# A hybrid block on one core: shorter norms and a new order in the first block, one product per projection in time mixing, channel mixing's norm on another engine

## The edit

- First block: the layer norm is applied as (x - mean) * rstd, so the two steps that made the bias are gone. For both RMS norms a constant column is put beside the data, so that the sum of squares holds the epsilon, and a factor is moved into the step that applies the norm (or into the weights); one GpSimd step per norm is gone. The 22 identity products at the start become 13, and 13 more stand between the early steps. The lists of all four engines have a new order.
- Time mixing: before, each of the three projections was two products (weights times tm on h, weights times 1 - tm on the h of the token before). Now GpSimd makes the difference of the two, VectorE makes three shares from it, and each projection is one product; the steps that made the two sets of weights are gone.
- Channel mixing's norm and the `+ 1` of the receptance gate move from GpSimd to ScalarE.
- Most steps beside the units get new places, most of them one or two units earlier.

```diff
@@ first block
             def rsqrt_var(s):
-                link(nc.gpsimd.tensor_tensor(rstd[:, a:b], veps[:, a:b], core.mhalf[:, a:b], ALU.pow))
-                link(nc.gpsimd.tensor_tensor(nbias[:, a:b], mv[:, a:b, 0], rstd[:, a:b], ALU.mult))
-                nc.gpsimd.tensor_scalar(nbias[:, a:b], nbias[:, a:b], -1.0, 0.0, ALU.mult,
-                                        ALU.add).then_inc(rstd_ready, 1)
+                nc.gpsimd.tensor_tensor(rstd[:, a:b], veps[:, a:b], core.mhalf[:, a:b],
+                                        ALU.pow).then_inc(rstd_ready, 1)
             def rms_g(n):
                 pool.wait_ge(ssq2_ready, n + 1)
-                link(nc.gpsimd.tensor_scalar(ms2[:, i:i + 1], ssq2[:, i:i + 1], 1.0 / INNER, EPS, ALU.mult, ALU.add))
-                nc.gpsimd.tensor_tensor(rms2[:, i:i + 1], ms2[:, i:i + 1], core.mhalf[:, 0:1],
+                nc.gpsimd.tensor_tensor(rms2[:, i:i + 1], ssq2[:, i:i + 1], core.mhalf[:, 0:1],
                                         ALU.pow).then_inc(rms2_ready, 1)
...
-            warm_up(22)
+            warm_up(12)
+            keep_warm(0)
             turn_x(0)
+            keep_warm(1)
+            keep_warm(2)
+            keep_warm(3)
+            keep_warm(4)
             project_q(0, 0)
+            turn_x(1)
             project_q(0, 1)
-            turn_x(1)
+            turn_x(2)
...
@@ time mixing, TensorE
             def project(j, bank, made):
-                nc.tensor.matmul(bank[:, :], w_now[:, j, :], hT[:, 1:SEQ + 1], start=True, stop=False)
-                nc.tensor.matmul(bank[:, :], w_prev[:, j, :], hT[:, 0:SEQ], start=False, stop=True).then_inc(made, 1)
+                nc.tensor.matmul(bank[:, :], w_rkvo[:, j, :], shared_h[:, j, :], start=True, stop=True).then_inc(made, 1)
...
-                    if at == (16, 1):
+                    if at == (15, 0):
                         turn_h(s)
-                    if at == (16, 2):
+                    if at == (16, 0):
                         key(s)
...
-                    if at == (24, 0):
+                    if at == (22, 0):
                         output(s)
-                    if at == (26, 0):
+                    if at == (25, 2):
                         turn_c(s)
-                    if at == (29, 2):
+                    if at == (28, 2):
                         hidden(s, 0)
...
@@ ScalarE
+            def apply_c(s, tiles):
+                if tiles[0] == 0:
+                    act.wait_ge(rstd_c, s + 1)
+                for c in tiles:
+                    i = TPS * s + c
+                    nc.scalar.activation(hc[:, c, :], x4[:, i, :], ACT.Identity, scale=ln_c.rstd[:, i:i + 1],
+                                         bias=ln_c.nbias[:, i:i + 1]).then_inc(hc_ready, 1)
+            def gate_r(s):
+                act.wait_ge(er_ready, s + 1)
+                nc.scalar.activation(e_r[:], e_r[:], ACT.Identity, bias=1.0).then_inc(er1_ready, 1)
...
@@ VectorE
+            def share(s, j):
+                made, which = ((k_made, 0), (r_made, 2), (v_made, 1))[j]
+                dve.wait_ge(step_ready, s + 1)
+                if s:
+                    dve.wait_ge(made, s)
+                nc.vector.scalar_tensor_tensor(shared_h[:, which, :], step_h[:], col(core, ("tmk", "tmv", "tmr")[which]),
+                                               hT[:, 0:SEQ], ALU.mult, ALU.add).then_inc(shared_ready, 1)
...
+                    if at == (15, 1):
+                        share(s, 0)
+                    if at == (16, 0):
+                        scan_max(s)
+                        share(s, 1)
+                    if at == (16, 2):
+                        share(s, 2)
@@ GpSimd
-            def mixes():
...
+            def step(s):
+                if s == 0:
+                    pool.wait_ge(zeroed, 1)
+                else:
+                    pool.wait_ge(shared_ready, 3 * s)
+                pool.wait_ge(hT_ready, s + 1)
+                nc.gpsimd.tensor_tensor(step_h[:], hT[:, 1:SEQ + 1], hT[:, 0:SEQ], ALU.subtract).then_inc(step_ready, 1)
```

More of the change, by code:

```diff
@@ L258, in fill_constants @@
                 nc.gpsimd.memset(core.ones[:], 1.0).then_inc(core.consts_ready, 1)
+                for k in range(2):
+                    nc.gpsimd.memset(g[:, k, INNER:INNER + 1], (INNER * EPS) ** 0.5)
+                nc.gpsimd.memset(q[:, :, P:P + 1], (P * EPS) ** 0.5)
                 nc.gpsimd.memset(core.ident[:], 0.0).then_inc(core.consts_ready, 1)
@@ L422, in _ @@
             gating(4)
+            skip_x(6)
+            skip_x(7)
             weigh_x(8)
+            gating(5)
+            skip_x(8)
             decay_x(8)
             rms_g(4)
-            skip_x(7)
-            skip_x(8)
-            gating(5)
+            rms_g(5)
+            gating(6)
             weigh_x(9)
             skip_x(9)
+            weigh_x(10)
             decay_x(9)
-            weigh_x(10)
-            rms_g(5)
-            gating(6)
             decay_x(10)
             decay_x(11)
-            skip_x(10)
-            decay_x(12)
+            gating(7)
             rms_g(6)
[L440 to L443, removed]
             weigh_x(11)
             weigh_x(12)
-            gating(9)
+            rms_g(7)
+            gating(8)
+            decay_x(12)
+            skip_x(10)
+            skip_x(11)
+            skip_x(12)
+            gating(9)
+            rms_g(8)
+            skip_x(13)
+            rms_g(9)
+            rsqrt_out()
+            gating(10)
             weigh_x(13)
-            rms_g(8)
-            rsqrt_out()
-            skip_x(12)
+            rms_g(10)
+            gating(11)
             decay_x(13)
[L452 to L457, removed]
             weigh_x(14)
             rms_g(11)
-            skip_x(15)
             gating(12)
@@ L621, in apply_norm @@
                 dve.wait_ge(hT_ready, SEQS)
-                ln_apply(nc.vector, shared.ln, x, shared.norm, 0, normed)
+                for i in range(TPS):
+                    nc.vector.tensor_scalar(shared.norm[:, i, :], x[:, i, :], shared.ln.mv[:, i, 0:1],
+                                            shared.ln.rstd[:, i:i + 1], ALU.subtract, ALU.mult).then_inc(normed, 1)
             def split_x():
@@ L683, in _ @@
             new_state(2)
+            closing(1)
+            masking(5)
             joining(3)
-            closing(1)
+            mixing(4)
+            new_state(3)
             taps(3, 2)
-            mixing(4)
+            closing(2)
             mixing(5)
-            split_low(4)
-            split_low(5)
+            masking(6)
             joining(4)
-            new_state(3)
-            closing(2)
             taps(3, 3)
-            new_state(4)
-            masking(6)
             joining(5)
-            closing(3)
             masking(7)
             mixing(6)
+            new_state(4)
             mixing(7)
+            joining(6)
+            closing(3)
+            masking(8)
             new_state(5)
+            tile_stats(0)
+            tile_stats(1)
+            tile_stats(2)
             closing(4)
-            joining(6)
-            masking(8)
+            tile_stats(3)
+            tile_stats(4)
             new_state(8)
+            masking(9)
+            joining(7)
             mixing(8)
-            tile_stats(0)
             closing(5)
[L710 to L713, removed]
             mixing(9)
+            new_state(9)
+            split_low(4)
             joining(8)
             closing(6)
+            tile_stats(5)
+            new_state(10)
+            closing(7)
             joining(9)
-            tile_stats(2)
+            masking(10)
             mixing(10)
[L720 to L724, removed]
             tile_stats(6)
+            tile_stats(7)
             masking(11)
-            tile_stats(7)
             tile_means()
-            new_state(10)
+            joining(10)
             closing(8)
@@ L732, in _ @@
             mixing(11)
-            joining(10)
+            masking(13)
+            mixing(12)
+            new_state(11)
             joining(11)
-            mixing(12)
+            mixing(13)
+            new_state(12)
             apply_norm()
-            new_state(11)
+            split_low(5)
             closing(9)
-            masking(13)
+            joining(12)
+            new_state(13)
+            joining(13)
+            closing(10)
             masking(14)
[L741 to L747, removed]
             closing(11)
             masking(15)
-            joining(13)
+            mixing(14)
+            mixing(15)
+            split_x()
             joining(14)
-            mixing(15)
+            joining(15)
+            closing(12)
+            closing(13)
             split_low(6)
-            closing(12)
-            joining(15)
-            closing(13)
+            split_low(7)
+            split_low(8)
             closing(14)
-            split_low(7)
             closing(15)
-            split_low(8)
         @block.scalar
```

(172 more changed lines are left out.)

511 lines of the change are left out of this document (240 added, 271 removed).

## The program it belongs to

```python
def reference(...):
    x = x + attn_a(layernorm(x))   # state-space block: "first block" below
    x = x + ffn(layernorm(x))      # shared branch + top 2 of 8 experts
    x = x + attn_b(layernorm(x))
    x = x + ffn(layernorm(x))

def attn_b(x, ...):
    x = ln(x, ln0_w, ln0_b)
    h = ln(x, ln1_w, ln1_b)
    xx = time_shift(h)                       # h of the token before
    xk = h * tmk + xx * (1 - tmk)            # the same for xv, xr
    k, v = xk @ Wk.T, xv @ Wv.T
    sr = sigmoid(xr @ Wr.T)
    x = x + (sr * wkv(-exp(time_decay), time_first, k, v)) @ Wo.T
    h2 = ln(x, ln2_w, ln2_b)                 # channel mixing's norm
    xk2 = h2 * cmk + time_shift(h2) * (1 - cmk)      # xr2 with cmr
    kv = square(relu(xk2 @ Wfk.T)) @ Wfv.T
    return x + sigmoid(xr2 @ Wfr.T) * kv
```

## Where the time went without the edit

| | before |
|---|---|
| time, median of 3 runs | 495.52 us |
| profiled execution: its time, its span | 494.99 us, 493.3 us |
| TensorE matmul busy | 471.2 us (96%) |
| VectorE busy | 390.1 us (79%) |
| ScalarE busy | 355.8 us (72%) |
| GpSimd busy | 365.6 us (74%) |
| granted TensorE clock, mean | 0.999 |
| share of TensorE in the chain of waits | 54% |

### One profiled run, no edit

The page is one execution under the profiler, slowest core; times in us unless marked ns, Lnnn a source line. Parts: engine busy times, 40 slices in busy tenths (PEclk is TensorE's granted clock), DMA queues, the critical chain, the costliest instruction groups (busy, mean ns, idle before and its releaser), DMA issues.

```text
span 493.3 us, 10648 instructions
## 1 busy us (share of the span) xinstructions
PE 471.2 (96%) x3706; PEld 326.2 (66%) x3706; DVE 390.1 (79%) x1044; ACT 355.8 (72%) x687; POOL 365.6 (74%) x448
## 2 busy tenths in 40 slices
PE   7898999999799999998999999999999989999996
PEld 7575789988466666666565756576666756666664
DVE  5899999678766868899878897978887868467765
ACT  1699999774857867955896858694877566858652
POOL 4655886986485776799878978987989586456662
PEclk9999999999999999999999999999999999999999
DMA  7000222000200000000000000000000000000000
GB/s 268 23 2 1 66 64 66 0 2 2 72 1 0 2 1 2 3 0 1 2 1 1 1 2 1 0 2 2 2 18 5 2 1 23 2 1 1 23 1 23
DMA packets 7061, 8.51 MB, mean 17 GB/s; under 512 B 608, under 2 KB 5216, under 8 KB 7008
## 3 DMA queue, kind: packets, MB, share of 16 engines
q1 hardware_dynamic: 7008, 7.83, 4.9%
HBM read 6.78 MB, written 1.05 MB: 16 GB/s over the span
## 4 chain that ended last, share of the span: by engine, by line
PE 54%; DVE 9%; POOL 5%; ACT 4%; issue 2%; DVEq 0%; ACTq 0%; POOLq 0%
PE bank L1577 9%; PE bank L1581 9%; PE bank L1578 9%; PE bank L1604 5%; PE bank L1606 5%; PE bank L1605 5%; PE bank L1721 3%; PE bank L1704 2%; PE bank L1647 2%; PE bank L1648 2%; POOL b_hc L2250 1%; DVE x L1965 1%; DVE b_hid L1939 1%; PE bank L1611 1%; PE bank L1632 1%
## 5 line engine op out<-in xcount | busy, mean ns | idle before, releaser
L2188 POOL TENSOR_TENSOR b_hid_lo<-b_hid,b_hid_hi 128x512 f16<-128x512 f32 x143 | 166.9, 1179 | 51.4 <-ACT b_hid_hi L1783 49.3
L1939 DVE SCALAR_TENSOR_TENSOR b_hid<-bank,b_silu 128x512 f32<-128x512 f32 x144 | 97.7, 688 | 55.4 <-ACT b_silu L1776 38.1
L1776 ACT ACTIVATE b_silu<-bank 128x512 f32<-128x512 f32 x144 | 85.8, 596 | 57.7 <-PE bank L1581 56.6
L1577 PE MATMUL bank<-x_hi,wsplit 128*128 128x512 f16 x284 | 107.7, 379 | 2.4 <-ACT b_silu L1776 1.9
L1581 PE MATMUL bank<-x_lo,wsplit 128*128 128x512 f16 x284 | 107.6, 379 | 0.0
L1578 PE MATMUL bank<-x_hi,wsplit 128*128 128x512 f16 x284 | 107.6, 379 | 0.0
L1783 ACT CAST b_hid_hi<-b_hid 128x512 f16<-128x512 f32 x144 | 88.2, 612 | 22.2 <-DVE b_hid L1939 21.9
L1604 PE MATMUL bank<-wsplit,b_hid_hi 128*128 128x128 f16 x576 | 100.2, 219 | 2.5 <-POOL b_hid_lo L2188 1.7
L1605 PE MATMUL bank<-wsplit,b_hid_hi 128*128 128x128 f16 x576 | 100.1, 219 | 0.0
L1606 PE MATMUL bank<-wsplit,b_hid_lo 128*128 128x128 f16 x576 | 100.1, 219 | 0.0
L1965 DVE SCALAR_TENSOR_TENSOR x<-bank,b_w_branch,x 128x128 f32<-128x128 f32 x256 | 71.5, 341 | 12.1 <-PE bank L1606 11.9
(11 more groups left out here) (247 smaller groups left out, 947.9 us busy)
## 6 DMA issues: line engine op xcount, KB each, us to landing
moe_raw<-in_moe SPq DMA_DIRECT2D x9, 384.0 KB, 3.7
x<-in_x SPq DMA_DIRECT2D x4, 256.0 KB, 4.4
out<-x SPq DMA_DIRECT2D x3, 256.0 KB, 2.3
rope<-in_rope SPq DMA_DIRECT2D x1, 512.0 KB, 5.9
wzx<-in_wzx SPq DMA_DIRECT2D x1, 386.0 KB, 6.3
b_w_rkvo<-in_w_rkvo SPq DMA_DIRECT2D x1, 256.0 KB, 2.6
b_w_fk<-in_w_fk SPq DMA_DIRECT2D x1, 256.0 KB, 2.9
b_w_fv<-in_w_fv SPq DMA_DIRECT2D x1, 256.0 KB, 3.3
```

The lines of the kernel that those rows point to most:

```text
L1577: nc.tensor.matmul(dst, hi, x_hi[:, q % 2, :], start=True, stop=False)
L1776: nc.scalar.activation(silu[:, 2 * (u % 2) + blk, :], gate_ps[blk][:, :], ACT.Silu, scale=GU_UNSCALE).then_inc(silu_ready, 1)
L1939: nc.vector.scalar_tensor_tensor(hid[:, 2 * (u % 2) + blk, :], up_ps[blk][:, :], GU_UNSCALE * H_SCALE, silu[:, 2 * (u % 2) + blk, :], ALU. ...
L2188: nc.gpsimd.tensor_tensor(hid_lo[:, slot, :], hid[:, 2 * (u % 2) + blk, :], hid_hi[:, slot, :], ALU.subtract).then_inc(lo_ready, 1)
```

## A guess before measuring

TensorE was taken as the limit of the 72 mixture units, with VectorE and GpSimd nearly full in one stretch. Sum: 495.5 - 10.3 - 3 - 2 + 2 = 482.2 us; predicted 482 us, range 477 to 488.

## On the chip

New time over old: 0.9838, so faster.

The changed kernel takes 487.24 us (486.78 to 487.46, 4 runs) against 495.45 us (4 runs) for the kernel before; the ratio is 0.9838, 95% interval 0.9823 to 0.9852. It is faster by 8.2 us, where 13.5 us were forecast.

A forecast was written before the change was run, and what follows sets the result against it.

The forecast's parts named there:

- gains and losses beside the units that the sum had as 2 us each: Beside the units: 2 us won by channel mixing's norm and earlier steps, 2 us lost to a fuller VectorE.
- The first block: First block: transposes start about 1.3 us earlier, two short GpSimd steps after each power go; 3 us won in all.
- 10.3 us leave the limiting engine: Time mixing's projections, four sequences: twelve f32 products of 0.86 us each dropped from TensorE, taken as the limit; 10.3 us won.
- 2 us lost to a fuller VectorE: Beside the units: VectorE gets twelve shares, around 193 to 203 us of the first sequence and its like; 2 us lost.
- The way to slower: 72 units: shares and earlier steps delay in-order VectorE, each waits some 0.2 us; 14 us, ending at 497; slower 0.04.

## Afterwards

### Why the prediction was right or wrong

The direction and the range (477 to 488 us) held, the main reason did not. That 487.24 us lies inside, 0.8 us under the upper end, is in part luck: the largest term of the sum, 10.3 us for the dropped products, is worth nothing by itself, and gains and losses beside the units that the sum had as 2 us each came out larger.

**The main cause of the outcome.** The kernel became 8.2 us faster (495.45 to 487.24 us) by two parts. The first block gives 3.0 us: with the old first block put back the changed kernel took 490.27 us. The rest comes from the new places beside the units (with the shares, and the steps that went from GpSimd to ScalarE) and the single products together, and from neither alone. With the second products left out of the kernel before, and nothing else changed, it took 494.81 us against 494.95, ratio 1.0000 (0.9990 to 1.0011): the products alone are worth nothing. With every product issued twice in the changed kernel it took 493.47 us, and in its trace the part behind unit 3, where the first block no longer counts, is 0.9 us longer than before: the new places and shares alone are worth nothing there either. With both, that part is 4.4 us shorter. In us, from the first gate product of one unit to that of another:

| units | old places, two products | old places, one | new places, every product twice | new places, one (as changed) |
|---|---|---|---|---|
| 3 to 27 (sequence 0) | 109.20 | 109.18 | 113.88 | 113.03 |
| 27 to 54 (sequences 1 to 3) | 159.24 | 159.13 | 154.89 | 150.48 |
| 54 to the end | 88.42 | 88.42 | 88.98 | 88.97 |
| 3 to the end | 356.86 | 356.73 | 357.75 | 352.48 |

**"10.3 us leave the limiting engine" failed.** The step was to read TensorE's busy share (27.26 of 29 us in one stretch, 23.00 of 23 in another) and two products that follow each other in the chain of waits as proof that TensorE sets the pace there. In the old order the lists of VectorE, ScalarE and GpSimd set it: without the second products TensorE's busy time fell from 471.2 to 463.7 us, the span did not fall (493.3 and 493.9 us), and between 195 and 410 us the pauses that ended with a low half of GpSimd or an addition of VectorE grew from 1.7 to 6.1 us and those before channel mixing's norm from 1.8 to 4.3 us. The page gave a hint that was passed over: TensorE held only 54% of the span in the chain of waits, at 96% busy; without the second products it was 39%, at 94%. The Trainium skill (Perfetto Trace Analysis, section Identifying the Most-Contended Engine) says that the busy share of matmuls is no good measure of how near a kernel is to the peak, since they are pipelined. How near this one is no run here shows; its busy share was 96% and 94% at the same time of execution.

**What made the products count after all** was that the new places let sequences 1 to 3 run closer to TensorE's pace. Eight of the twelve dropped products stand in units 27 to 54. There they are worth 0.1 us in the old places (159.24 to 159.13 us) and 4.4 us in the new ones (154.89 to 150.48); the new places alone give another 4.4 us (159.24 to 154.89). Which of the moved steps did this was not taken apart; the wait before channel mixing's norm, 1.8 us before, is 0.0 after its move to ScalarE, and no run moved that norm alone.

**"2 us lost to a fuller VectorE" had the right sign and was too small.** From unit 3 to unit 27 the changed kernel takes 113.03 us against 109.20 before, a loss of 3.8 us in a stretch where four products (3.4 us at 0.86 us each) were dropped. The loss is in two units, 20 and 21 (7.2 us, part of which is won back by unit 27), where TensorE pauses for 1.78 and 3.43 us; some 1.2 us of it is half clock behind the second pause (unit 21 takes 8.73 us, but 7.54 us with the same pause and the full clock when every product is issued twice). For the shares themselves TensorE waits only 0.5 us in all. But VectorE works in order, and from 186 to 213 us, with three shares in its list, it is busy for 25.70 of 27 us, against 22.34 before; the addition that ends the first pause stands at the end of this stretch. In the lists of GpSimd and ScalarE the division of sequence 0 and the first norm of sequence 1, each brought forward, meet there as well. How much of the loss is due to the shares and how much to the places is not shown: no run took the shares off VectorE. Nor is it shown that the loss could be had back. With one low half put first the kernel took 487.68 us, with a scan moved as well 486.98, and both pauses stayed in their units with other releasers or lengths; with sequence 0's tail apart it took 490.11, with sequence 1's norms later 491.85, with both 494.04, and what these had won by unit 23 was lost again by unit 27. Whether other places would keep the 3.8 us stays open.

**The first block was right** in size, though only estimated: 3 us forecast, 3.0 measured by the medians, 3.3 in the traces at unit 3. The transposes start 2.0 us earlier, where 1.3 were counted; the remaining gain was not taken apart.

**The way to slower**, 0.2 us per unit in every unit because VectorE is held up, did not come in that form. The ground on which it was given little chance did not hold either: VectorE had 2.7 us free between 200 and 216 us in the old order, but 1.1 us (14.90 of 16 busy) in the new one, and the first sequence's shares stand earlier still, from 186.9 us on.

Put together: 3.3 us won up to unit 3, 3.8 lost to unit 27, 8.8 won to unit 54, 0.5 lost behind (not looked into), 7.7 us of span; the terms of the forecast added up to 13.3.

### What to carry to other kernels

A busy share of 96% does not say that an engine sets the pace where in-order lists wait for each other: look at what would release the same instruction next, and, where a kernel can be run, price a piece of work by leaving it out or issuing it twice before counting its duration as gain. Where a kernel repeats a unit, compare the start of the same unit in both traces: a table of such starts shows where time is won and where it is given back. When a pause has two or three releasers that end within a microsecond of each other, moving one of them only changes the name in the bracket.

### What was not expected of the hardware

TensorE's granted clock fell to half (1.2 GHz) from 220.2 us for 3.41 us in the changed kernel's trace, right behind the pauses of 1.78 and 3.43 us. It isn't tied to such a pause alone: in the traced execution with every product issued twice TensorE paused 0.83 and 3.44 us at the same place, and the clock stayed full:

```profile
213.44 0.22 PE L1628 MATMUL bank<-wsplit,b_hid_hi 128*128 128x128 f16 x1 [0.83 <-DVE x L2011]
220.97 0.23 PE L1628 MATMUL bank<-wsplit,b_hid_hi 128*128 128x128 f16 x1 [3.44 <-POOL b_hid_lo L2254]
```

Nor is it fixed by the program: the four executions of the changed kernel were granted 1.000, 0.996, 0.996 and 0.991 of the clock on average, and took 486.78, 487.06, 487.41 and 487.46 us.

A scan on VectorE and an elementwise step on GpSimd lengthen each other. In the timeline of the kernel after, the numerator's scan takes 2.25 us (1.36 in the same place before), and the two low halves beside it 3.06 us, where two take 2.28 elsewhere:

```profile
209.31 2.25 DVE L2128 TENSOR_TENSOR_SCAN b_aa<-b_expo,b_e2v 128x512 f32<-128x512 f32 x1
```

```profile
209.21 1.26 POOL L2291 TENSOR_TENSOR b_den<-b_expo,b_bb 128x512 f32<-128x512 f32 x1
210.55 3.06 POOL L2253 TENSOR_TENSOR b_hid_lo<-b_hid,b_hid_hi 128x512 f16<-128x512 f32 x2
```

The Trainium skill (SBUF — State Buffer, section Who interferes with whom) says that a VectorE instruction with two inputs in SBUF contends with a GpSimd instruction that reads SBUF, and that the ports they share are an exclusive lock. The traces agree. The numerator's scan has two inputs; in the eight places where the two kernels run it, it began 0.25 to 1.16 us before the end of a GpSimd step and took 1.33 to 2.25 us, each time that overlap and 1.1 us more, as if it did nothing until the step had ended. In the other direction the agreement is in size: the low halves began 1.0 us before the scan ended and were 0.8 us longer.
